# One 128-row load for two blocks' reverse sums in a graph network kernel

### What does this kernel compute?

```python
def _weighted_mean_agg(ft, w, src, dst, n_nodes):
    m = ft[src] * w[:, None]
    msum = jax.ops.segment_sum(m, dst, num_segments=n_nodes)
    wsum = jax.ops.segment_sum(w, dst, num_segments=n_nodes)
    ...
neigh1 = _weighted_mean_agg(feat, w, src, dst, n)   # forward sums
neigh2 = _weighted_mean_agg(feat, w, dst, src, n)   # reverse sums: the roles of src and dst are swapped
```

### What was edited?

Blocks are paired. `AT` becomes two tiles, one for source buckets 0 to 24 and one for 25 to 48, each with a place for both blocks of a pair; one load of all 128 partition rows fills one block's place, so a pair has four loads of about 1.6 MB where it had sixteen of 392 KB. PE multiplies a bucket of both blocks, one after the other, into the same PSUM address (`start` on the first, `stop` on the second), so a pair has 17 banks to add where it had 34. The reverse groups stand at every second step, and run up to two bodies behind the cells. `turn_save` has a slot for every block, and `hrow` has four places. The order of the rows in the index tables (`slots`, `rels`) is rearranged to fit the 128-row load. A third body is added behind the loop to finish the last pair.

```diff
@@ -71,7 +69,12 @@
-TGS = -(-BUCKETS // TG)
+PAIRS_OF = NBATCH // 2
+FIRST_HIS = -(-BUCKETS // 2)
+HIS = (range(0, FIRST_HIS), range(FIRST_HIS, BUCKETS))
+GROUPS_IN = [-(-len(his) // TG) for his in HIS]
+TGS = sum(GROUPS_IN)
+MIDDLE = HALVES // 2
 ...
-    turn_save = dram("turn_save", (2, HALF, KEYS, P), F32)
+    turn_save = dram("turn_save", (NBATCH, HALF, KEYS, P), F32)
 ...
-                AT = sb("g_AT", [P, 2, BUCKETS * P], F32, ctx)
+                AT = [sb(f"g_AT{h}", [P, 2, len(HIS[h]) * P], F32, ctx) for h in range(2)]
-                hrow = sb("g_hrow", [P, 2, D + 1], F32, ctx)
+                hrow = sb("g_hrow", [P, 4, D + 1], F32, ctx)
 ...
-                def reversed_at(s):
-                    if s < LATE:
-                        return [(-2, TGS - 2 - LATE + s)]
-                    return [(-2, TGS - 2), (-2, TGS - 1)] if s == LATE else [(-1, s - 1 - LATE)]
-                def tiles_of(k):
-                    return range(TG * k, min(TG * (k + 1), BUCKETS))
+                def pair_known(p):
+                    return not isinstance(p, int) or 0 <= p < PAIRS_OF
+                def odd(i):
+                    return i % 2 if isinstance(i, int) else i & 1
+                def reversed_at(i, bb, s):
+                    if s >= MIDDLE:
+                        p, h, place = i - 1, bb, s - MIDDLE
+                    else:
+                        p, h, place = (i - 1, 0, s + MIDDLE) if bb == 1 else (i - 2, 1, s + MIDDLE)
+                    if not pair_known(p):
+                        return []
+                    if place % 2 == 0 and place // 2 < GROUPS_IN[h]:
+                        return [(p, h, place // 2)]
+                    return [(p, h, k) for k in range(HALVES // 2, GROUPS_IN[h])] if place == HALVES - 1 else []
+                def tiles_of(h, k):
+                    return HIS[h][TG * k:TG * (k + 1)]
+                def group(p, h, k):
+                    return TGS * p + GROUPS_IN[0] * h + k
+                def rev_bank(h, k):
+                    return ps_rev[(GROUPS_IN[0] * h + k) % 2]
                 def over_bodies(eng, body):
                     over_batches(eng, body, peeled=2)
                     for bb in range(2):
                         body(NBATCH // 2, bb)
+                    body(NBATCH // 2 + 1, 0)
 ...
-                        def store(n, bb, q):
+                        def store(n, q):
                             sp.wait_ge(evacd, HALVES * n + q + 3)
-                            sp.dma_start(turn_save[bb, CQ * q:CQ * (q + 1), :, :].rearrange("c k l -> k c l"),
+                            sp.nop(nofuse=True)
+                            sp.dma_start(turn_save[bass.ds(n, 1), CQ * q:CQ * (q + 1), :, :].rearrange("o c k l -> k (o c) l"),
                                          X[0:KEYS, q % XR, :].rearrange("k (c l) -> k c l", c=CQ)).then_inc(stored[q // QT_HALVES], 16)
-                        def load_turned(m, b, y):
-                            sp.wait_ge(stored[y // 2], 16 * QT_HALVES * (m + 1))
-                            sp.nop(nofuse=True)
-                            sp.dma_start(AT[y:P:EIGHTHS, b, :],
-                                         turn_save[b, HALF // EIGHTHS * y:HALF // EIGHTHS * (y + 1), :, :].rearrange("c (j h) l -> (c j) (h l)", j=GRP)
-                                         ).then_inc(turned[b], 16)
+                        def load_turned(p, b, h):
+                            for z in range(QUARTERS):
+                                sp.wait_ge(stored[z], 16 * QT_HALVES * (2 * p + b + 1))
+                                sp.nop(nofuse=True)
+                            if not (isinstance(p, int) and p < 1):
+                                sp.wait_ge(rev_made, group(p - 1, h, GROUPS_IN[h] - 1) + 1)
+                                sp.nop(nofuse=True)
+                            rows = turn_save[bass.ds(2 * p + b, 1)].rearrange("o c (j h) l -> (o c j) h l", j=GRP)
+                            sp.dma_start(AT[h][:, b, :], rows[:, HIS[h].start:HIS[h].stop, :].rearrange("s h l -> s (h l)")).then_inc(turned[h], 16)
                         def body(i, bb):
                             n = 2 * i + bb
-                            if known(n):
-                                if isinstance(n, int) and n == 0:
-                                    load_runs(n, bb)
-                                if known(n - 2):
-                                    sp.wait_ge(turned[bb], 16 * EIGHTHS * i)
-                                    sp.nop(nofuse=True)
+                            if isinstance(n, int) and n == 0:
+                                load_runs(n, bb)
                             for q in range(HALVES):
                                 if known(n):
-                                    store(n, bb, q)
-                                if q in (1, 2) and known(n - 1):
-                                    load_turned(n - 1, 1 - bb, EIGHTHS - 3 + q)
-                                if known(n) and 9 <= q < 15:
-                                    if q == 9 and known(n - 2):
-                                        sp.wait_ge(rev_made, TGS * (n - 1))
-                                        sp.nop(nofuse=True)
-                                    load_turned(n, bb, q - 9)
+                                    store(n, q)
+                                if bb == 0 and q == 3 and pair_known(i - 1):
+                                    load_turned(i - 1, 1, 0)
+                                if bb == 0 and q in (9, 11) and pair_known(i - 1):
+                                    load_turned(i - 1, (q - 9) // 2, 1)
+                                if bb == 1 and q == 9 and pair_known(i):
+                                    load_turned(i, 0, 0)
                                 if q == 5 and known(n) and known(n + 1):
                                     load_runs(n + 1, 1 - bb)
 ...
-                                if e == RPB - GR:
-                                    if n >= 2:
-                                        g.wait_ge(rev_made, TGS * (n - 1))
-                                    g.indirect_dma_start(hrow[:, n % 2, 0:D], None, table,
+                                if e == RPB - 1:
+                                    if n >= 4:
+                                        g.wait_ge(rev_made, TGS * (n // 2 - 1))
+                                    g.indirect_dma_start(hrow[:, n % 4, 0:D], None, table,
 ...
-                        def add_rev(n, s):
-                            for back, k in reversed_at(s):
-                                m = n + back
-                                if not known(m):
-                                    continue
-                                at = tiles_of(k)
-                                v.wait_ge(rev_made, TGS * m + k + 1)
+                        def add_rev(i, bb, s):
+                            for p, h, k in reversed_at(i, bb, s):
+                                at = tiles_of(h, k)
+                                v.wait_ge(rev_made, group(p, h, k) + 1)
                                 v.tensor_tensor(rev[:, at.start:at.stop, :], rev[:, at.start:at.stop, :],
-                                                ps_rev[(back + n_parity[0] + k) % 2][:, 0:len(at) * (D + 1)].rearrange("p (t d) -> p t d", t=len(at)),
+                                                rev_bank(h, k)[:, 0:len(at) * (D + 1)].rearrange("p (t d) -> p t d", t=len(at)),
                                                 ALU.add).then_inc(rev_added, 1)
-                        n_parity = [0]
 ...
-                        def backward(m, b, i, k):
-                            g = TGS * m + k
-                            pe.wait_ge(rev_added, g + 1)
+                        def backward(p, h, k):
+                            pe.wait_ge(rev_added, group(p, h, k) + (2 if (h, k) == (0, 0) else 1))
                             if k == 0:
-                                pe.wait_ge(turned[b], 16 * EIGHTHS * (i + 1))
-                                pe.wait_ge(gathered[b], 16 * (i + 1))
-                            for t, hi in enumerate(tiles_of(k)):
-                                last = pe.matmul(ps_rev[(b + k) % 2][:, t * (D + 1):(t + 1) * (D + 1)], AT[:, b, hi * P:(hi + 1) * P],
-                                                 hrow[:, b, :], start=True, stop=True)
+                                pe.wait_ge(turned[h], 32 * (p + 1))
+                                if h == 0:
+                                    for b in range(2):
+                                        pe.wait_ge(gathered[b], 16 * (p + 1))
+                            for t, hi in enumerate(tiles_of(h, k)):
+                                at = hi - HIS[h].start
+                                for b in range(2):
+                                    last = pe.matmul(rev_bank(h, k)[:, t * (D + 1):(t + 1) * (D + 1)], AT[h][:, b, at * P:(at + 1) * P],
```

(32 more changed lines are left out.)

### What does the profiler show before the change?

One profiled execution on the slowest core, in us unless ns is written; L12 is line 12 of the kernel. 1 busy time (PEld: TensorE's weight loads), 2 busy tenths in 40 slices (PEclk: granted clock), 3 DMA queues, 4 the chain that ended last, 5 costly groups with the idle time before them and its releaser, 6 DMA issues. The chain is left out here.

```text
span 9325.0 us, 221484 instructions
## 1 busy us (share of the span) xinstructions
PE 8295.5 (89%) x54969; PEld 6586.8 (71%) x54970; DVE 5838.0 (63%) x12428; ACT 5420.3 (58%) x14197; POOL 4943.9 (53%) x5229
## 2 busy tenths in 40 slices
PE   5999999989897999989988888888885999999998
PEld 4888888888884777766656666666663666666666
DVE  6888888888885777751145555555554555555555
ACT  5777777777774444430026767676754555555555
POOL 5666666666660000000007777777760777777775
PEclk8999999999998999999989999999997999999999
DMA  6888888888881222235544444444430222222222
GB/s 193 224 227 226 227 224 227 226 226 227 225 226 43 111 110 117 110 125 192 190 143 116 118 118 118 118 118 118 118 112 28 74 73 73 73 73 73 73 73 69
DMA packets 963534, 1294.60 MB, mean 139 GB/s; under 512 B 187018, under 2 KB 821186, under 8 KB 934210
## 3 DMA queue, kind: packets, MB, share of 16 engines
q1 hardware_dynamic: 769858, 837.45, 30.7%
q0 software_dynamic: 193536, 455.41, 17.7%
HBM read 906.61 MB, written 385.62 MB: 139 GB/s over the span
## 5 line engine op out<-in xcount | busy, mean ns | idle before, releaser
L1823 POOL DMA_INDIRECT x<-table,p_gidx x1632 | 1546.5, 948 | 2377.7 <-ACT p_gidx L1860 1957.9
L672 POOL DMA_INDIRECT g_G<-table,g_runs x1776 | 1686.5, 950 | 769.9 <-issue 479.5
L2275 POOL DMA_INDIRECT c_G<-table,c_gidx x1632 | 1548.4, 949 | 505.2 <-issue 497.1
L820 PE MATMUL g_ps_cell<-g_loh,g_kw 128*98 128x128 f32 x9472 | 1254.1, 277 | 29.2 <-DVE g_kw L743 29.2
L831 PE MATMUL g_ps_rev<-g_hrow,g_AT 128*128 128x129 f32 x7252 | 1054.6, 284 | 192.3 <-DMA g_AT<-turn_save 155.1
L820 PEld LDWEIGHTS g_ps_cell<-g_loh,g_kw 128*98 128x98 f32 x9472 | 1127.5, 168 | 29.7 <-DVE g_kw L743 29.4
L1913 PE MATMUL p_ps_sum<-x 128*96 128x256 f32 x3264 | 898.4, 398 | 231.5 <-DVE hid L1849 221.3
L798 ACT COPY g_X<-g_ps_cell 98x512 f32<-98x512 f32 x1184 | 681.4, 576 | 720.8 <-PE g_ps_cell L820 697.9
L831 PEld LDWEIGHTS g_ps_rev<-g_hrow,g_AT 128*128 128x128 f32 x7252 | 930.2, 197 | 239.9 <-issue 184.0
L1913 PEld LDWEIGHTS p_ps_sum<-x 128*96 128x96 f32 x3264 | 468.7, 163 | 646.0 <-ACT x L1878 260.3
L1849 DVE TENSOR_TENSOR hid<-hid,p_ps_sum 96x256 f32 x1632 | 678.0, 415 | 375.2 <-DVE hid L1849 372.1
(11 more groups left out here) (344 smaller groups left out, 15168.1 us busy)
## 6 DMA issues: line engine op xcount, KB each, us to landing
turn_save<-g_X SPq DMA_DIRECT2D x1184, 196.0 KB
g_AT<-turn_save SPq DMA_DIRECT2D x592, 392.0 KB
adj_save<-a_A SPq DMA_DIRECT2D x74, 1568.0 KB, 5.1
a_A<-adj_save SPq DMA_DIRECT2D x74, 1568.0 KB, 6.6
c_ed<-in_edge_dram SPq DMA_DIRECT2D x1632, 25.0 KB
g_G<-table,g_runs POOLq DMA_INDIRECT x1776
p_lhs<-in_edge_dram SPq DMA_DIRECT2D x1632, 16.0 KB
x<-table,p_gidx POOLq DMA_INDIRECT x1632
```

The source lines that it names most:

```text
L672: g.indirect_dma_start(G[:, e % GR, q, 0:D], None, table, bass.IndirectOffsetOnAxis(ap=runs[:, n % 2, 0, RQ * e + q:RQ * e + q + 1], axis= ...
L820: last = pe.matmul(ps_cell[q % 2][0:KEYS, r * P:(r + 1) * P], kw[:, b, cell, :], loh[:, b, cell, :], start=True, stop=True)
L1823: g.indirect_dma_start(G[:, H * b + q, :], None, table2, bass.IndirectOffsetOnAxis(ap=gidx[:, b, q:q + 1], axis=0)).then_inc(gathered[b], 16)
L2275: g.indirect_dma_start(G[:, H * b + q, :], None, table, bass.IndirectOffsetOnAxis(ap=gidx[:, b, q:q + 1], axis=0)).then_inc(gathered[b], 16)
```

### What were the times without the change?

| what | before |
|---|---|
| time, median of 3 runs | 9322.11 us (9304.29 to 9326.89) |
| profiled execution, its own time | 9326.77 us |
| profiled execution, span | 9325.0 us |
| PE busy over the span | 8295.5 us (89%) |
| VectorE busy | 5838.0 us (63%) |
| ScalarE busy | 5420.3 us (58%) |
| GpSimd busy | 4943.9 us (53%) |
| DMA, mean over the span | 139 GB/s |

### Did it help?

Change in run time: -3.1%.

| | before | after |
|---|---|---|
| time, median of 4 runs each | 9321.03 us (9304.29 to 9326.89) | 9027.52 us (9025.99 to 9035.84) |
| ratio to before, 95% interval | | 0.969 (0.9673 to 0.9707) |
| profiled span | 9325.0 us | 9026.5 us |
| PE busy | 8295.5 us | 8178.8 us |
| VectorE busy | 5838.0 us | 5566.0 us |

What follows compares the result with a forecast made beforehand. The prediction took PE as the busiest engine (635.5 of 700 us), held up chiefly by waits for AT. Its terms, 230 - 70 - 10 = 150 us less, gave 9,170 us, range 9,070 to 9,290.

Steps and rivals of the forecast that it cites:

- the forecast cause: PE's waits for the load of AT, 41.7 us in the 700 us stretch, 2.3 us each time, and slow clock behind.
- gross gain: PE's wait for AT, VectorE's adds and clock: 62 us in 19.7 blocks, 3.1 us a block, 230 us in 74.
- a late load: Second block's first half, loaded at step 3, needed at step 8: 1 to 2 us wait a pair, clock lost, 70 us.
- the tail: The last pair's loads and products, with no cells beside them, cost 10 us.
- PE's wait for the weighed rows: Listed among PE's waits in the stretch at 15.8 us, but not counted in the 62 us to be gained.
- PE's busy time for equal work: Products stay, as many matmuls of the same shapes; only the missing 0.02 of clock, about 13 us a stretch, counted.
- "Nothing allows much more.": Limit on the gain: GpSimd's gathers with issue gaps need 574.5 us of 700, and DMA 0.87 of it.
- "VectorE isn't what PE mostly waits for.": VectorE loses half its adds, 83 of 165.5 us, but PE mostly waits for something else.
- The rate of the loads: The fourth load's 1.6 MB, at 226 GB/s, takes 7 us behind the queued stores, with about 10 us available.
- The forecast way to the slower side: 1.6 MB loads delay stores, then ScalarE and PE: 2 us more a pair, about 9,400 us; slower had chance 0.08.

### Why was the prediction wrong in size?

The main cause of the gain is that PE stopped standing for the load of AT. In the 700 us stretch before, PE idled 41.7 us for it, 2.12 us a block; after the change 12.1 us, 0.55 us a block. Behind the waits came time at the lower clock: 14 of 140 stretches of 5 us before, none after. Wait and clock together are some 2.4 us a block, 175 of the stage's 286 us, and the kernel before with its reverse products begun three of 16 steps later (and the gather of their rows `hrow` moved with them), which removed both, became 187 us faster.

That was also the forecast cause. The step that failed is the sum, 230 - 70 - 10 = 150 us for a measured 293, gross gain less what a late load and the tail give back, and first of all the gross gain, 230 us where the rows come to some 328:

- **The gross gain, put at 230 us.** It added PE's waits for AT and for VectorE's adds to 13 us of clock in a stretch, 3.1 us a block. The net fall was 3.9 us a block, 286 us in 74 blocks; with the 0.55 us that PE still waits for AT added back, it is 4.4 us gross, 328 in all. Two things were mis-sized. PE's wait for the weighed rows was listed and then treated as staying: it fell from 0.80 to 0.26 us a block, 40 us. And PE's busy time for equal work was taken to fall only by the clock as the long stretch shows it, 0.66 us a block; it fell by 1.41, 55 us more. The 5 us stretches give 0.8 of that to the clock. Some more is time that counts as busy just after a wait: six matmul instructions at full clock took 0.94 us behind an idle stretch and 0.83 without one, and PE had 4.9 recorded waits a block before and 2.0 after, some 0.3 us as an estimate. The last 0.3 us stay unexplained.
- **Given back for the fourth load of a pair, the one that starts only five steps before its use, put at 70 us.** The wait of 1 to 2 us once a pair was forecast rightly (11 waits, 12.1 us, so 41 us in all), but no slow clock followed. Over the whole stage PE waited 43.7 us for AT, 155.1 before. Issuing that load one step sooner, or in two parts, removed the wait and brought only some 20 us, as in both cases PE's wait for the weighed rows grew, from 5.8 to 19.1 and 16.3 us of 700.
- **The tail, put at 10 us.** The time from the last cell's matmul to the last reverse product's start grew from 29.1 to 35.9 us, by 7 us.
- **The sum with these sizes** is 230 + 40 + 55 - 41 - 7 = 277 us, 9 short of what the stage gained.
- **"Nothing allows much more."** The limits named beside it don't say so. GpSimd's 574.5 us of 700 and the DMA engines' 0.87 leave at least 0.13 of 35.6 us a block, some 340 us in 74 blocks as an estimate, so 293 us lay inside them.
- **"VectorE isn't what PE mostly waits for."** True of its work: with half of the adds' work cut out of the kernel before, 20 us came off; cut out of the kernel with the products begun later, with two banks or with three, none. But it missed the handing back of the banks. With two banks and a group at every step, two groups share a step once a block, and one needs a bank whose add stands in VectorE's program behind 2.7 us of other work, the one-hot matrices of the next cells. In the kernel before this wait lies under the wait for AT, so it has next to no row of its own, and a third bank alone brought at most 0.3%. Take the wait for AT away and it appears: with the products begun three steps later the kernel took 9,132 us, with a third bank as well 9,063. The change dodges it by putting a group of twelve matmul instructions at every second step; with a bank for each block again, it took 9,141 us at best.
- **The rate of the loads, taken as 226 GB/s.** It did no harm to the forecast wait, but it hid why the old loads came late. It is the stage's mean, and after the change the mean was 255 GB/s at a lower DMA share. Sixteen rows at a stride of eight partitions cost the hardware queue 0.55% of the engines' time for a MB; 128 rows 0.45%. In the kernel before, four loads of 32 rows at a stride of four in place of eight such loads took 163 us off, with start, banks and adds as they were. In the changed kernel, going back to 16 rows at a stride of eight took it to 9,446 us, slower than before the change. The Trainium skill (SBUF — State Buffer, Door 1: The DMA port swizzle) would have said so beforehand, as its rule gives the old loads 8 of 16 ports; the runs agree with it.

The forecast way to the slower side, stores held up behind the large loads, did not come with loads of 1.6 MB over all rows: in the changed kernel no wait of ScalarE for its stores is among its rows of that stretch. It did come where the loads were slow or larger. With the same loads cut into 16 rows at a stride of eight ScalarE stood 72.1 us of 700 for its stores (9,446 us), and with one 3.2 MB load a block in the kernel before 29.3 us (9,177 us).

So the parts overlap and don't add up. Against the kernel before, 32-row loads alone took 163 us off, a start three steps later alone 187, a third bank alone about 20, and all three together 318 us (8,995 us, ratio 0.9658, interval 0.9642 to 0.9674). That version has no pairs and no sum in PSUM, keeps all 34 adds of two blocks, and is at least as fast as the changed kernel. The sum in PSUM has no worth of its own that the runs can show: it is one of two ways to let two blocks' groups through the banks in time, the other being a third bank.

### What carries over to other kernels?

Where a wait stands at the first instruction of a block, ask what else that instruction waits for: the next wait in the same place is hidden, and is the bound on what the removal brings. Before lengthening or merging loads, work out how the destination's partitions are spread, since here rows next to each other (0.77% of the engines' time for a MB), or at a stride of eight (0.57%), cost more for the same bytes than all 128 (0.45%). And judge a ring of banks by how many steps lie between a product and the add that frees its bank in the other engine's program order, not by how busy that engine is.

### What did the hardware show that was not expected?

- The same 1.6 MB cut into eight loads: 16 adjacent rows each, 10,290 us and 0.77% of the engines' time for a MB; 16 rows at a stride of eight, 9,446 us and 0.57%; all 128 rows each, 9,070 us and 0.47%.
- After PE's waits of up to 1.5 us for AT in the changed kernel the granted clock stayed at 1.00 throughout the stretch; before, 9 of 18 waits of 1.4 to 3.2 us had stretches at 0.66 to 0.94 behind them, one of 1.8 us among them and the longest, 3.2 us, not. In the kernel before, the first eight matmul instructions for cells took 1.04 us after the 2.31 us wait that ended at 1556.31 us, and 1.76 us after the 2.65 us wait that ended at 1519.60 us. What decides between the two the runs leave open.

The timeline of the kernel before shows both, the short and the long eight:

```profile
1519.60 0.93 PE L831 MATMUL g_ps_rev<-g_hrow,g_AT 128*128 128x129 f32 x6 [2.65 <-DMA g_AT<-turn_save]
1520.37 1.76 PE L820 MATMUL g_ps_cell<-g_loh,g_kw 128*98 128x128 f32 x8
...
1556.31 0.93 PE L831 MATMUL g_ps_rev<-g_hrow,g_AT 128*128 128x129 f32 x6 [2.31 <-DMA g_AT<-turn_save]
1557.08 1.04 PE L820 MATMUL g_ps_cell<-g_loh,g_kw 128*98 128x128 f32 x8
```
